# First loads and GpSimd's row work in another order, and the norm behind an MLP split between ScalarE and VectorE

## The edit

The adjacency and the two small tables are loaded only once the first weights are there, and the rows come in one transfer in another order. The column sum of `adj` is computed next to the sum of squares and no longer in `fuse_layer_1`, and GpSimd splits the rows before its first norm. Seven fillers stand before the first product instead of nine, and one before the first key product. `scale_3` becomes three steps: VectorE's `shift_3` (minus mean times reciprocal deviation), ScalarE's `normalise_3`, VectorE's `gain_3` over both tiles; `residual_4` becomes one wide add. The LSTM's two semaphores for its cell become one. All four engines' lists are ordered anew; the diff shows only the parts of them that stand at the two ends.

```diff
 TENSOR = """
-    first_fill:0 fuse:0 keys:0 sum_squares:0 fuse:1 values:0 squaring:0 scores:0 keys:1 values:1 squaring:1 scores:1
...
+    first_fill:0 fuse:0 keys:0 fuse:1 values:0 sum_squares:0 scores:0 keys:1 values:1 squaring:0 scores:1 squaring:1
+    keys:2 sum_diagonal:2 turn_probs:0 fuse_layer_1:0 squaring:2 scores:2 squaring:3 mix:0 turn_probs:1 squaring:4
...
 SCALAR = """
-    m_gelu:3 m_copy:3 m_gelu:4 m_gelu:5 m_gelu:6 m_gelu:7 m_copy:4 m_copy:5 t_norm2:3 m_gelu:8 m_gelu:9 m_gelu:10
-    m_gelu:11 m_copy:6 m_copy:7 m_gelu:12 m_gelu:13 m_gelu:14 m_gelu:15 m_norm1a:0 m_norm1a:1 m_norm1a:2 m_norm1a:3
-    m_norm1a:4 m_norm1a:5 m_norm1a:6 m_norm1a:7
...
+    m_gelu:3 m_copy:3 m_gelu:4 m_gelu:5 m_copy:4 m_gelu:6 m_gelu:7 m_copy:5 t_norm2:3 m_norm3:0 m_gelu:8 m_gelu:9
+    m_gelu:10 m_gelu:11 m_copy:6 m_norm3:1 m_norm3:2 m_copy:7 m_gelu:12 m_gelu:13 m_gelu:14 m_gelu:15 m_norm3:3
+    m_norm1a:0 m_norm3:4 m_norm3:5 m_norm1a:1 m_norm1a:2 m_norm3:6 m_norm3:7 m_norm1a:3 m_norm1a:4 m_norm1a:5
+    m_norm1a:6 m_norm1a:7
...
 GPSIMD = """
-    causal:0 constants:0 root:0 rstd:0 rstd:1 split_rows:0 rstd:2 rstd:3 rstd:4 rstd:5 rstd:6 rstd:7 t_rstd0:0
...
+    causal:0 constants:0 root:0 split_rows:0 rstd:0 rstd:1 rstd:2 rstd:3 rstd:4 rstd:5 rstd:6 rstd:7 t_rstd0:0
...
 def setup_scalar(act, a, t, s):
+    act.wait_ge(s["fuse_loaded"][0], 16)
     act.dma_start(t["adjs"][:, :, :], a["adjs"]).then_inc(s["adj_loaded"], 16)
+    act.dma_start(t["brow"][0:1, 0:6, :], a["brow"].rearrange("(a j) n -> a j n", a=1)).then_inc(s["rows_loaded"], 16)
     act.dma_start(t["cols"][:, :], a["cols"]).then_inc(s["rows_loaded"], 16)
-    brow = a["brow"].rearrange("(a j) n -> a j n", a=1)
-    act.dma_start(t["brow"][0:1, 0:5, :], brow[:, 0:5, :]).then_inc(s["rows_loaded"], 16)
-    act.dma_start(t["brow"][0:1, 6:7, :], brow[:, 5:6, :]).then_inc(s["rows_loaded"], 16)
 
 
...
     def split_rows(_):
 
         pool.wait_ge(s["sum_copied"], 1)
-        pool.wait_ge(s["rows_loaded"], 48)
-        nc.gpsimd.tensor_tensor(t["brow"][:, 2, :], t["brow"][:, 2, :], t["brow"][:, 6, :], ALU.add).then_inc(s["row_step"], 1)
+        pool.wait_ge(s["rows_loaded"], 32)
+        nc.gpsimd.tensor_tensor(t["brow"][:, 3, :], t["brow"][:, 3, :], t["brow"][:, 0, :], ALU.add).then_inc(s["row_step"], 1)
         pool.wait_ge(s["row_step"], 2)
-        nc.gpsimd.tensor_copy(t["bpart"][:, 0, :, :], t["brow"][:, 0:6, :]).then_inc(s["parts_ready"], 1)
...
     def first_fill(_):
         pe.wait_ge(s["idle_ready"], 1)
-        fill(nc, t, b_G[0][:, :, :], 9)
+        fill(nc, t, b_G[0][:, :, :], 7)
...
         nc.tensor.matmul(b_eig[:, 2, 0:1], t["ones"][:, :], t["sums"][:, 0:1], start=True, stop=True) \
             .then_inc(s["squares_summed"], 1)
+        nc.tensor.matmul(b_eig[0:1, 3, :], t["ones"][:, 0:1], t["adjT"], start=True, stop=True).then_inc(s["squares_summed"], 1)
 
     def fuse_layer_1(_):
 
         pe.wait_ge(s["gat_loaded"], 16)
         pe.wait_ge(s["row_step"], 1)
-        nc.tensor.matmul(b_rows[0:1, 3, :], t["ones"][:, 0:1], t["adjT"], start=True, stop=True)
         for j in range(2):
             x = nc.tensor.matmul(b_rows[:, j, :], t["W1gT"], t["avec"][:, j, :], start=True, stop=True)
         x.then_inc(s["summed"], 1)
...
     def norm_square(_):
-        dve.wait_ge(s["squares_summed"], 1)
+        dve.wait_ge(s["squares_summed"], 2)
         vec.tensor_scalar(t["stat"][:, 0:1], b_eig[:, 2, 0:1], 4e-30, None, ALU.add).then_inc(s["sums_ready"], 1)
+        vec.tensor_copy(t["brow"][0:1, 6, :], b_eig[0:1, 3, :]).then_inc(s["sum_copied"], 1)
...
     def copy_fused_1(_):
         dve.wait_ge(s["summed"], 1)
         vec.tensor_copy(t["a1rep"][:, :], b_rows[:, 0, :])
-        vec.tensor_copy(t["a2rep"][:, :], b_rows[:, 1, :])
-        vec.tensor_copy(t["brow"][0:1, 5, :], b_rows[0:1, 3, :]).then_inc(s["sum_copied"], 1)
+        vec.tensor_copy(t["a2rep"][:, :], b_rows[:, 1, :]).then_inc(s["sum_copied"], 1)
 
...
     def keys(a):
+        after(pe, s["key_copied"], a)
+        if a == 0:
+            fill(nc, t, b_val[:, :, :], 1)
         pe.wait_ge(load["G_ready"], 1 if a == 0 else 2)
         xT_there(a)
-        after(pe, s["key_copied"], a)
         nc.tensor.matmul(b_key[:, :, :], t["Gqk"][:, :], xT_of(t, a), start=True, stop=True).then_inc(s["key_done"], 1)
 
...
-        vec.tensor_tensor(gate[G], gate[I], gate[G], ALU.mult).then_inc(s["fresh"][b], 1)
+        vec.tensor_tensor(gate[G], gate[I], gate[G], ALU.mult).then_inc(s["kept"][b], 1)
...
-        dve.wait_ge(s["kept"][b], kept_before(k + 1))
-        dve.wait_ge(s["fresh"][b], kept_before(k + 1))
+        dve.wait_ge(s["kept"][b], 2 * kept_before(k + 1))
         vec.tensor_tensor(state, gate[F], gate[G], ALU.add).then_inc(s["cell"][b], 1)
...
-            x = nc.scalar.activation(M["done"][:, i * PART + k, :], M["res4"][:, b, k, :], ACT.Identity, bias=M["shift"][:, b, k:k + 1],
+            x = nc.scalar.activation(M["done"][:, i * PART + k, :], M["res4"][:, b, k, :], ACT.Identity, bias=M["shift"][1][:, b, k:k + 1],
                                      scale=M["norms"][1][3][:, b, k:k + 1])
         x.then_inc(s["normed_a"], 1)
-    return dict(m_copy=copy_turned, m_gelu=gelu, m_norm1a=normalise_4)
+    def normalise_3(i):
+
+        b = i % RING
+        act.wait_ge(s["norms"][0]["shift_ready"], i + 1)
+        after(act, s["res4_ready"], i - RING + 1)
+        for k in range(PART):
+            x = nc.scalar.activation(M["part"][:, b, k, :], M["res3"][:, b, k, :], ACT.Identity, bias=M["shift"][0][:, b, k:k + 1],
+                                     scale=M["norms"][0][3][:, b, k:k + 1])
+        x.then_inc(s["norms"][0]["normed"], 1)
+    return dict(m_norm3=normalise_3, m_copy=copy_turned, m_gelu=gelu, m_norm1a=normalise_4)
...
-    def scale_3(i):
-
+    def shift_3(i):
         b = i % RING
-        after(dve, s["res4_ready"], i - RING + 1)
-        dve.wait_ge(s["norms"][0]["stats_ready"], i + 1)
-        for k in range(PART):
-            x = nc.vector.scalar_tensor_tensor(M["part"][:, b, k, :], M["res3"][:, b, k, :], M["norms"][0][1][:, b, k, 0:1],
-                                               t["rep"][:, 4, :], ALU.subtract, ALU.mult)
-        x.then_inc(s["norms"][0]["normed"], 1)
+        after(dve, s["norms"][0]["normed"], i - RING + 1)
+        minus_mean(nc, dve, M["shift"][0][:, b, :], M["norms"][0][1][:, b], M["norms"][0][3][:, b, :], i, s["norms"][0])
+
+    def gain_3(i):
+        b = i % RING
+        dve.wait_ge(s["norms"][0]["normed"], i + 1)
+        nc.vector.tensor_tensor(M["part"][:, b], M["part"][:, b], over(t["rep"][:, 4, :], PART), ALU.mult).then_inc(s["gained"], 1)
 
     def residual_4(i):
         b = i % RING
-        dve.wait_ge(s["norms"][0]["normed"], i + 1)
+        dve.wait_ge(s["gained"], i + 1)
         dve.wait_ge(s["skip_ready"], i + 1)
         after(dve, s["normed_a"], i - RING + 1)
-        dve.wait_ge(s["norms"][0]["rstd_ready"], i + 1)
-        for k in range(PART):
-            x = nc.vector.scalar_tensor_tensor(M["res4"][:, b, k, :], M["part"][:, b, k, :], M["norms"][0][3][:, b, k:k + 1],
-                                               M["skip"][:, i * PART + k, :], ALU.mult, ALU.add)
-        x.then_inc(s["res4_ready"], 1)
+        nc.vector.tensor_tensor(M["res4"][:, b], M["part"][:, b], half(M["skip"], i), ALU.add).then_inc(s["res4_ready"], 1)
...
-        brow=_np.stack([given[n] for n in ("L3_gnn_bc", "L3_gnn_bo", "L3_gnn_b2", "L2_gnn_bg0", "L2_gnn_bg1", "L3_gnn_be2")]),
+        brow=_np.stack([given[n] for n in ("L3_gnn_be2", "L3_gnn_bc", "L3_gnn_bo", "L3_gnn_b2", "L2_gnn_bg0", "L2_gnn_bg1")]),
```

More of the change, by code:

```diff
@@ L85 @@
[L85 to L94, removed]
@@ new lines @@
+    squaring:6 turn_x:5 turn_probs:3 values:4 mix:3 squaring:7 scores:5 turn_probs:4 turn_x:6 sum_diagonal:8
+    values:5 squaring:8 mix:4 squaring:9 scores:6 turn_probs:5 squaring:10 values:6 turn_x:7 sum_diagonal:11 mix:5
+    squaring:11 scores:7 squaring:12 turn_probs:6 squaring:13 values:7 sum_diagonal:14 squaring:14 mix:6 squaring:15
+    spread_1:0 turn_probs:7 squaring:16 project_1:0 spread_1:1 spread_2:0 mix:7 sum_diagonal:17 project_1:1
+    squaring:17 project_2:0 spread_2:1 spread_1:2 squaring:18 project_2:1 squaring:19 token_products:0
@@ new lines @@
+    sum_diagonal:20 spread_1:3 squaring:20 project_1:2 squaring:21 token_products:2 project_1:3 squaring:22
+    spread_2:2 spread_2:3 token_products:4 project_2:2 sum_diagonal:23 token_products:6 squaring:23 project_2:3
+    squaring:24 state_products:6 token_products:1 squaring:25 token_products:3 rayleigh_product:0 token_products:8
+    rayleigh_sums:0 token_products:10 state_products:10 token_products:5 token_products:12 state_products:12
+    token_products:7 state_products:7 token_products:14 fill_products:9 token_products:9 token_products:16
@@ new lines @@
+    state_products:16 fill_products:11 token_products:11 token_products:18 state_products:11 state_products:18
```

(99 more changed lines are left out.)

70 lines of the change are left out of this document (12 added, 58 removed).

## What the kernel has to compute

```python
def _L3_gnn_ref(x, L, adjacency, Wc, bc, g1, be1, Wq, Wk, Wv, Wo, bo, g2, be2, W1, b1, W2, b2, g3, be3):
    lam_max = jnp.linalg.eigvalsh(L)[-1] + 1e-08
    ...
    x2 = _layernorm(x1 + o, g2, be2)
    m = gelu(x2 @ W1 + b1) @ W2 + b2
    return _layernorm(x2 + m, g3, be3)

x = _layernorm(x + _L0_gnn_ref(x, adj, ...))
x = _layernorm(x + _L1_gnn_ref(x, adj, ...))
x = _layernorm(x + _L2_gnn_ref(x, adj, ...))
x = _layernorm(x + _L3_gnn_ref(x, adj, adj, ...))
```

## Baseline

| what | value |
| --- | --- |
| time, median of 3 runs | 249.34 us (249.16 to 250.38) |
| the profiled execution's own time | 249.07 us |
| its span on the slowest core | 247.3 us (all cores 242.2 to 247.3) |
| PE / DVE / ACT / POOL busy in the span | 215.5 / 180.5 / 168.7 / 49.5 us |
| mean PE clock granted on the slowest core | 0.965 of full speed |

### One profiled run, no edit

One profiled execution on the slowest core, in us unless ns is written; L12 is line 12 of the kernel. 1 busy time (PEld: TensorE's weight loads), 2 busy tenths in 40 slices (PEclk: granted clock), 3 DMA queues, 4 the chain that ended last, 5 costly groups with the idle time before them and its releaser, 6 DMA issues.

```text
span 247.3 us, 4807 instructions; the slowest of 8 cores (242.2 to 247.3 us)
## 1 busy us (share of the span) xinstructions
PE 215.5 (87%) x1468; PEld 167.4 (68%) x1468; DVE 180.5 (73%) x663; ACT 168.7 (68%) x460; POOL 49.5 (20%) x69
## 2 busy tenths in 40 slices
PE   6698969989999989999999988988999897899800
PEld 2487959979776757685778776564867766589700
DVE  1347999888985576666555888889587938389993
ACT  2044786895498189866766844558679899977625
POOL 2100184220110000000000012203253033223663
PEclk9679999999999999999999999999999999999965
DMA  5989100000000000000000000000000000000013
GB/s 89 251 252 316 44 1 3 1 2 3 0 1 0 3 3 0 3 0 0 0 0 3 0 1 0 3 1 0 4 0 3 4 0 3 0 1 3 11 55 106
DMA packets 6861, 7.22 MB, mean 29 GB/s; under 512 B 1202, under 2 KB 5811, under 8 KB 6580
## 3 DMA queue, kind: packets, MB, share of 16 engines
q1 hardware_dynamic: 6544, 6.76, 9.9%
q10 hardware_dynamic: 292, 0.15, 0.2%
HBM read 5.85 MB, written 1.05 MB: 28 GB/s over the span
## 4 chain that ended last, share of the span: by engine, by line
PE 50%; DVE 20%; ACT 16%; issue 7%; DMA 3%; POOL 2%; POOLq 0%; ACTq 0%; DVEq 0%; SPq 0%
PE bank L1068 8%; ACT raw L1320 7%; PE bank L1043 4%; PE bank L1021 3%; PE bank L1023 3%; PE bank L1022 3%; DMA x<-in_xT_dram 3%; PE bank L664 3%; PE bank L540 3%; DVE mlp_st L294 2%; PE bank L700 2%; ACT gate L1085 2%; PE bank L421 2%; ACT res L1356 2%; DVE val L1607 2%
## 5 line engine op out<-in xcount | busy, mean ns | idle before, releaser
L1085 ACT ACTIVATE gate<-bank,cols 128x512 f32<-128x512 f32 (+2 forms) x78 | 40.5, 561 | 10.6 <-PE bank L1068 8.7
L1490 POOL TENSOR_TENSOR tr_rstd<-tr_var,half 128x4 f32<-128x4 f32 x12 | 12.7, 1062 | 116.3 <-DVE tr_var L309 116.3
L1068 PE MATMUL bank<-state,raw 128*128 128x256 f32 (+2 forms) x96 | 28.4, 439 | 0.1
L1021 PE MATMUL bank<-token_high,W_high 128*128 128x256 f32 (+2 forms) x60 | 22.6, 377 | 1.1 <-ACT gate L1085 1.1
L1320 ACT ACTIVATE raw<-bank,tr_top 128x128 f32<-128x128 f32 x64 | 22.5, 407 | 0.0
L1068 PEld LDWEIGHTS bank<-state,raw 128*128 128x128 f32 x96 | 17.5, 189 | 6.7 <-issue 2.9
L1022 PE MATMUL bank<-token_high,W_low 128*128 128x256 f32 (+2 forms) x60 | 19.7, 328 | 0.0
L1023 PE MATMUL bank<-token_low,W_high 128*128 128x256 f32 (+2 forms) x60 | 19.6, 327 | 0.0
L832 POOL TENSOR_TENSOR rstd<-var,half 128x4 f32<-128x4 f32 x8 | 8.1, 1016 | 44.7 <-DVE var L309 44.7
L1099 ACT ACTIVATE gate<-cell 128x512 f32<-128x512 f32 (+2 forms) x22 | 11.1, 511 | 7.6 <-DVE cell L1132 6.3
L1320 ACT ACTIVATION_READ_ACCUMULATOR raw<-bank,tr_top 128x1 f32 x64 | 15.9, 248 | 0.0
(11 more groups left out here) (219 smaller groups left out, 577.0 us busy)
## 6 DMA issues: line engine op xcount, KB each, us to landing
raw<-in_lstm_dram SPq DMA_DIRECT2D x2, 1024.0 KB, 13.7
x<-in_xT_dram SPq DMA_DIRECT2D x4, 256.0 KB, 6.4
X<-in_x_dram SPq DMA_DIRECT2D x4, 256.0 KB, 5.7
out_dram<-x SPq DMA_DIRECT2D x8, 128.0 KB, 1.9
Wlate<-in_late_dram SPq DMA_DIRECT2D x1, 704.0 KB, 14.0
rep<-in_affine_dram SPq DMA_DIRECT2D x1, 384.0 KB, 13.6
Wfuse<-in_fuse_dram SPq DMA_DIRECT2D x2, 128.0 KB, 5.1
bg<-bpart SPq DMA_DIRECT2D x9, 0.5 KB, 1.7
```

The costliest lines, as they stand in the source:

```text
L1021: nc.tensor.matmul(bank(t, k, b, g), t["W_high"][:, q, g, :], high, start=True, stop=False)
L1068: nc.tensor.matmul(bank(t, k, b, g), t["raw"][:, 1, q * GATES + g, :], view(L["state"], k, b), start=False, stop=True) \
L1085: nc.scalar.activation(view(L["gate"][g], k, b), bank(t, k, b, g), ACT.Tanh if g == G else ACT.Sigmoid, bias=t["cols"][:, q * GATES + g:q ...
L1490: nc.gpsimd.tensor_tensor(rs[:, :], var[:, :], t["half"][:, :], ALU.pow).then_inc(s["norms"][n]["rstd_ready"], 1)
```

## Forecast, written ahead of the run

The prediction took TensorE to hold the middle and summed each end by itself: 249.3 less 0.5, less 1.3, less a third of 3 us, written as 246.9 us, between 243.8 and 249.7 us.

## Measured

The kernel now needs 1.7% less time.

The changed kernel takes 245.57 us (median of 4 runs, 245.18 to 246.26) where the kernel before takes 249.25 us beside it: a ratio of 0.983, 95% interval 0.980 to 0.986. The medians are 3.7 us apart; by the ratio it is 1.7% of 249.25 us, 4.2 us. The prediction was 246.9 us. Times are medians of all executions, while every ratio is taken over the executions that ran in the faster of the chip's two states, so a ratio is not exactly the quotient of the two medians beside it. The profiled execution took 245.18 us, its span on the slowest core is 243.4 us, and the cores span 239.3 to 243.4 us.

What follows compares the result with a forecast made beforehand.

Steps and rivals of the forecast that it cites:

- the loads: At the start, the first weights load without sharing the queues with the adjacency transfer, about 0.5 us sooner.
- the tail: After TensorE has ended, VectorE sets the pace; fewer operations there give 1.3 us.
- a clock that might stay up: At the start, a shorter TensorE gap may keep the higher clock level, some 3 us; chance one in three.
- the middle held by TensorE: Between the kernel's two ends TensorE sets the time, so each end is summed by itself.
- VectorE's relief in the tail: In the tail, wide operations replace single-tile ones on VectorE: 0.25 us an item net, 2 us over eight.
- the last item's longer chain: At the tail's end, two more ScalarE operations of 484 ns and two handovers take back about 0.7 us.
- the delay of adj stays mostly hidden: At the start, the adjacency comes later, but its square sum now stands behind the value products; no size given.
- The way to slower: Before the last GELUs, ScalarE's normalisations wait for VectorE's shifts; TensorE's last products 3 us late, near 251 us; slower 0.14.

## Looking back

### Why the prediction was right, and which steps of it were wrong

**The main cause of the measured outcome.** Two parts carry the gain of 4.2 us (a ratio of 0.983 on 249.25 us). One is the norm in two parts: with it taken back the changed kernel has a ratio of 0.993 to the kernel before instead of 0.983, which is 2.5 us. The other is that GpSimd's split of the bias rows no longer runs beside VectorE's second normalisation: done alone in the kernel before (with the column sum of adj that the rows need), that move gave 1.75 us (250.23 to 248.48 us); taken back in the changed kernel it cost 1.1 us, with intervals that overlap (0.983 to 0.992 against 0.980 to 0.986). The rest of the change nets nothing: the new lists with rows, norm and loads as before took 250.41 us beside 250.27 us. That nothing is a sum of parts. From the first scores product to the first graph-convolution product these lists took 2.3 us less than the kernel before, up to the LSTM's last product 0.3 us more, and from there to the end 2.0 us more. The split norm brings back 2.8 us in that last stretch. It was never put into the kernel before by itself, so the 2.5 us are its worth with the new lists, and its worth without them is open.

**The sum came out near the time for a partly wrong reason.** The prediction took off 0.5 us for the loads, 1.3 us for the tail and a third of 3 us for a clock that might stay up. These terms add up to 246.5 us, not to the 246.9 us that it wrote; 245.57 us was measured, inside the forecast range of 243.8 to 249.7 us. The direction held. The closeness is in part luck: the tail gave 0.8 us net, on the slowest core the first key product came 0.2 us sooner and the granted clock still fell to 0.50, and the 4.0 us by which the attention stretch became shorter (43.3 to 39.3 us), the stall of 2 us among them, stood in no term.

**Missed: GpSimd against VectorE.** The prediction said nothing of the rows that GpSimd splits; it called the middle held by TensorE. In the kernel before, a pair of VectorE's normalisations at 33.11 us took 2.58 us, where the pair before took 0.59 us, and TensorE then stood idle 1.88 us. GpSimd ran a cast (0.81 us) and a subtraction (1.63 us) on one partition at that time, and VectorE's pair ended with the subtraction. With those two tiles normalised on ScalarE instead, and GpSimd's list left alone, the kernel before was 1.3 us faster and TensorE's wait shrank to 0.21 us. So it is the overlap of the two engines and not the place in GpSimd's queue. The Trainium skill, in "SBUF — State Buffer", section "Who interferes with whom", says that VectorE and GpSimd share a pair of SBUF ports, that a `tensor_scalar` can take it, and that whoever issues first has it for its whole instruction while the other "fully blocks"; the trace agrees on the block, with 1.79 us beside a subtraction of 1.63 us for an operation that otherwise takes 0.34 us. Which of the two issued first it does not settle: the record of the blocked operation starts at 33.90 us and that of the subtraction at 33.98 us. Not every VectorE operation was held up: a reduction of 128x512 values to their maxima took 0.67 us beside GpSimd's next subtraction (36.57 to 38.20 us), where it took 0.69 us at 32.12 us. The sign was there to be read ahead of the change: the maximum of that group of normalisations was 1795 ns beside a median of 340 ns.

**Under-sized: VectorE's relief in the tail, and nothing counted for the lists.** The prediction counted 0.25 us an item net, 2 us over eight items, less 0.7 us for the last item's longer chain, 1.3 us. With the norm put back into one part, the path from the last LSTM product to the end grew from 86.6 to 89.4 us, 2.8 us or 0.35 us an item, and by the ratios the kernel took 2.5 us more. The two groups of single-tile operations, 4.8 and 4.7 us busy, stand against wide ones of 3.2 and 3.2 us and 1.1 us of added shifts (2.3 us against 1.2 us): 9.5 less 7.5 us is 2.0 us of busy time. The runs do not tell where the other 0.8 us comes from. The 0.7 us for the last item's chain is not seen as a net loss. ScalarE had the room: with the norm in one part it was free for 7.4 of the 10 us from 230 us.

**The tail as a whole gained little over the kernel before.** From the last LSTM product to the end the path went from 87.4 to only 86.6 us. The new lists alone make it 89.4 us, so they cost 2.0 us there and the split norm brings back 2.8 us. In the changed kernel TensorE's last down product comes 1.7 us sooner after the LSTM, and 0.9 us of that is lost behind it, where VectorE still has its work to do. The prediction put 1.3 us on this stretch and nothing on the order of the lists; 0.8 us came. Which step of the lists costs the time is open, and so is whether they cost it only with the norm in one part, for which they were not made.

**Half right: the delay of adj stays mostly hidden.** The prediction said that the square sum's new place behind the value products hides the later adj. On the slowest core it did, since there the activations came late too: its first key product started at 7.73 us, and its sum of squares followed at 12.51 us without a wait. On five of the eight cores of the changed kernel TensorE did wait before the sum of squares, for 0.4 to 3.0 us. The timeline of core 3 shows GpSimd, then TensorE:

```profile
9.61 0.29 POOL L391 TENSOR_SCALAR_AFFINE_SELECT causal<-adjs 128x128 f32<-128x128 f32 x1 [9.16 <-DMA adjs<-in_adjs_dram]
...
10.90 0.52 PE L441 MATMUL bank<-sums,ones 128*128 128x1 f32 x2 [2.64 <-POOL ones L383]
```

GpSimd's first operation needs adj, its constants come behind it, and the sum of squares needs the constants. From the first key product to the first scores the median core took 5.6 us; it took 4.8 and 4.1 us in the two runs of the new lists that ask for adj at once, and 3.2 us in the kernel before. So part of that growth lies in the new order and not in adj. The medians of the times do not show the wait: with adj asked for at once the ratio was 0.985 against 0.983. It can set the time of one execution, though. In the profiled execution with the norm in one part, at 249.88 us the longest of ten, the slowest core had its first key product at 5.76 us and then waited 3.71 us ahead of the sum of squares.

**The clock's return came only where the activations were early.** The prediction gave one chance in three that a shorter gap keeps TensorE's clock at the higher level for 3 us. On the slowest core the gap grew to 3.04 us and the granted clock was 0.50 from 8 to 14 us, the lower of its two levels (1.2 GHz), as in the kernel before after an idle time of 2.64 us. The Trainium skill, in "TensorE: Matmul & The Clock Gate", section "Part 1: The HAM clock gate (the "warmup" mystery)", has the throttled clock as the state at rest, which activity releases; the trace agrees, with 0.50 after the idle time and 1.00 again from 16 us. On cores 0 and 4 of the changed kernel the gap was 0.63 and 0.55 us, the granted clock stayed at 1.00, and they had the shortest spans, 239.6 and 239.3 us. But six of the eight cores of the kernel before had 1.00 throughout the start as well, so this was no gain of the change. On cores 2, 3 and 7 of the changed kernel the wait for adj's constants (1.95 to 2.98 us) came ahead of a granted clock of 0.50 from 12 to 14 us.

**The way to slower did not open.** The prediction feared that ScalarE's new operations ahead of the last GELUs make TensorE's last products 3 us late. They came at 229.3 us instead of 234.1 us on the slowest cores, and 1.7 us sooner after the LSTM.

### What to carry to other kernels

Look at the maximum of each VectorE group, not only at its mean: one operation at five times its median, beside a GpSimd operation that ends with it, is the sign of a collision. Moving the GpSimd work to a stretch without that kind of operation was worth 1.75 us here for a stall of 2 us with TensorE waiting behind it. Where VectorE paces the tail and ScalarE is idle, try splitting a pair of fused single-tile operations into ScalarE's scale-and-shift and one wide multiply and add; here it was worth 2.5 us over eight items. Time an edited order of instructions with the other parts taken back: here it won ahead of the LSTM and lost as much behind it. And add up the terms of a forecast once more before it is written down.
